# One picked field fewer, all dots two samples at a time, zeros, mask and context behind the tables

## The chip, the core and the metric

The kernel runs on one core of a Trainium2 chip. The time is the device time of one execution in microseconds (us). Engines are called as in the profile: PE (TensorE, its weight loads PEld), DVE (VectorE), ACT (ScalarE), POOL (GpSimd) and SP (SyncE, which here only issues transfers). L311 is line 311 of the kernel before.

## What is computed

A recommendation model: 32 embedding tables are looked up for each of 512 samples, all pairs of the 32 vectors are multiplied, and three layers follow. All data are float32.

```python
e = jnp.stack([tbl_0[ids[:, 0]], ..., tbl_31[ids[:, 31]]], axis=1)    # 512 x 32 x 256
dots = jnp.einsum('bnd,bmd->bnm', e, e)                               # 512 x 32 x 32
z = dots[:, iu, ju]                        # the 496 pairs i < j of each sample
h = jnp.concatenate([z, dense_ctx], axis=1)                           # 512 x 512
h = jnp.maximum(h @ W_top1 + b_top1, 0.0)                             # 512 x 512
h = jnp.maximum(h @ W_top2 + b_top2, 0.0)                             # 512 x 256
y = h @ W_top3                                                        # 512 x 1
```

The tables have 1000, 1250 or 12500 rows of 256 numbers, 1 KB a row.

## The kernel before

**Fetched and picked fields.** 26 of the 32 fields are fetched: POOL issues indirect DMAs (L278), each of which gathers 128 rows. In a quarter (128 samples) two fields, the "singles", take one gather each over all 128 samples, and the other 24 take six "quads" for each block of 32 samples, a quad being four fields of 32 samples. That makes 26 gathers a quarter and 104 in all. They go through a ring of 32 slots in `x`; a slot comes free when PE has transposed what is in it (semaphore `turned`).

The other six fields (`PICKED`, with tables of 1000 rows) are picked by matmul: SP loads the whole table in four parts of 256 KB (`load_part`, L224, into six slots of `loads`), ACT copies a part into a float32r `high` and, as it stands, into PSUM (`split_high`, L570, which counts `staged`), DVE makes the rest `low` (`split_low`, L641) and a 0/1 matrix `hot` from the ids for each chunk of 128 rows (`one_hot`, L631), and PE multiplies both with it (`pick`, L296: for each chunk two `high` and two `low` matmuls of 128 x 512, L311). After a chunk's `low` matmuls PE counts `hot_used`. `one_hot` of chunk i waits for `hot_used` at i - 3, as there are four `hot` slots, and `split_high` of part p waits for it at 2 (p - 3), as there are four `high` slots. `load_part` of part i waits for `staged` at i - 5. There are 24 parts; after the parts in `EARLY_PARTS` PE also turns one step.

**Turning.** A step (`turn`, L284) transposes two gathers (the last six go singly), two halves of 128 numbers each, on PE into one of two PSUM banks (L292), and ACT copies them into `xt` (`copy_turned`, L554; L551 for quads, L543 for singles). There are 55 steps. Picked values are copied into `xt` quarter by quarter by `copy_later` (L594).

**Dots.** A block is 32 samples, 16 blocks in all. `dots(b, half)` (L319) multiplies `xt` with itself, for half a block at a time, in two forms. For the blocks of tiles in `PAIRED` (tile 0, blocks 0 to 3) one matmul takes two samples, 64 columns by 64, of which only the two 32 x 32 squares on the diagonal are wanted (L345). For the others `group_dots` (L351) takes one sample to a matmul, 32 by 32 (L355). A float32 matmul stands twice in the trace. The results go into one of two PSUM banks; DVE copies the wanted pairs out under a mask (`keep_pairs`, L648, `copy_predicated` at L661) into `pairs`, which has been filled with zeros, and counts `pairs_ready`. `dots(b)` waits for `pairs_ready` at b - 1.

**Layers.** The blocks form tiles of 4, 4, 4, 2 and 2. When a tile's pairs are there, `lay_out` (L374, L388) brings them into the order of layer 1 by matmuls with an identity, DVE adds the context (`add_dense`, L665), and layers 1 to 3 follow (L400, L434) with ReLUs on DVE. The order of PE's work is written out by hand (L456 to L507): in the loop over blocks b, steps of block b are turned (`turn_next`, L450), the two halves of `dots(b - 1)` run with turns and pieces of layers (`layers_piece`) between them, and the rest of the block's steps follow.

**SP's order.** The rows to gather come first, then the table parts with the ids of each field; after part 12 the mask `kept` and the zeros for both `pairs` (1 MB each, L248 to L251); after part 18 the context `dense` (1 MB, L253); and, once all parts are staged, the weights w1 (1 MB) and w2 (0.5 MB) into the slots of `loads`, and three small vectors. Before its first masked copy DVE waits for `kept_loaded`, `dense_loaded` and all five of `weights_loaded`.

Of the kernel before, what the change touches and what calls it, by code (L numbers as in the profile page):

```python
# [9 lines left out]
I32 = mybir.dt.int32  # L10
# [10 lines left out]
PICKED = (1, 2, 4, 5, 6, 8)  # L21
# [51 lines left out]

PAIRED = (0,)
FIRST_BLOCK = tuple(sum(TILE_BLOCKS[:t]) for t in range(TILES + 1))

EARLY_PARTS = (12, 14, 16, 18, 20, 22)
# [14 lines left out]
def build(nc, tables, rows, picked, picks, row_of, kept, zeros, w1, dense, b1, w2, b2, w3, y):  # L92
# [6 lines left out]
    with ExitStack() as ctx:  # L99
# [28 lines left out]

        kept_sb = sb("kept_sb", [P, (DUO + 1) * FIELDS], I32)
# [93 lines left out]
        def _(sp):  # L223
# [17 lines left out]
            for i in range(1, n_parts):  # L241
                load_part(i)
                if i == PARTS - 1:
                    sp.dma_start(rows_in[:, first:], rows[:, first:]).then_inc(rows_loaded[1], 16)
                if i % PARTS == PARTS - 1 and i < n_parts - 1:
                    load_picks(i // PARTS + 1)
                if i == n_parts // 2:
                    sp.dma_start(kept_sb[:, :], kept).then_inc(kept_loaded, 16)  # L248
                    for to in range(2):
                        sp.dma_start(pairs[to][:, :, :].rearrange("p f g -> p (f g)"),  # L250
                                     zeros.to_broadcast([P, DUO * FIELDS * TILE_GROUPS])).then_inc(pairs_zeroed[to], 16)  # L251
                if i == n_parts * 3 // 4:
                    sp.dma_start(dense_sb[:, :], dense).then_inc(dense_loaded, 16)  # L253
# [3 lines left out]
            sp.dma_start(w2_sb, w2.rearrange("p (c n) -> p c n", c=n1)).then_inc(weights_loaded, 16)  # L257
            sp.dma_start(b1_sb[:, :], b1).then_inc(weights_loaded, 16)
# [24 lines left out]
        def _(pe):  # L283
# [35 lines left out]
            def dots(b, half):  # L319

                if half == 0:
                    pe.wait_ge(xt_ready, STEP_OF[first_gather(b) + BLOCK_QUADS - 1] + 1)
                    if b % QUARTER_BLOCKS == 0:
                        pe.wait_ge(later_ready, later_pieces(b // QUARTER_BLOCKS + 1))
                    if b == 0:
                        pe.wait_ge(last_picked_ready, 1)
                        if N_PICKED % 2:

                            pe.wait_ge(picked_ready, PICK_COPIES * (N_PICKED - 1) + 1)
                    if b >= 2:  # L330

                        pe.wait_ge(pairs_ready, b - 1)
                groups = range(half * BLOCK_GROUPS // 2, (half + 1) * BLOCK_GROUPS // 2)
                if TILE_OF[b] not in PAIRED:
                    for g in groups:
                        last_one = group_dots(b, g, dots_ps[b % 2])
                else:

                    wide = DUO * FIELDS
                    for g in groups:  # L340
                        for h in range(HALVES):
                            for u in range(GROUP // DUO):
                                first = b % RING * BLOCK + g * GROUP + u * DUO
                                ins = xt[:, h, first:first + DUO, :].rearrange("p s f -> p (s f)")
                                last_one = nc.tensor.matmul(  # L345
                                    dots_ps[b % 2][u * wide:(u + 1) * wide, g * wide:(g + 1) * wide],
                                    ins, ins, start=(h == 0), stop=(h == HALVES - 1))
                if half == 1:
                    last_one.then_inc(dots_done, 1)

            def group_dots(b, g, bank):  # L351
                for h in range(HALVES):
                    for s in range(GROUP):
                        ins = xt[:, h, b % RING * BLOCK + g * GROUP + s, :]
                        last_one = nc.tensor.matmul(  # L355
                            bank[s * FIELDS:(s + 1) * FIELDS, g * FIELDS:(g + 1) * FIELDS],
                            ins, ins, start=(h == 0), stop=(h == HALVES - 1))
                return last_one
# [15 lines left out]
            def lay_out(t):  # L374
# [8 lines left out]
                for s in range(GROUP):  # L383
                    for upper in (True, False):
                        begin = s * FIELDS + (UPPER if upper else 0)
                        for q in range(QUARTERS):
                            first = (s % DUO * FIELDS if t in PAIRED else 0) + q * COLS + (UPPER if upper else 0)
# [87 lines left out]
            for b in range(BLOCKS - 1):  # L475
                more = turn_next(b)
                if b <= TILE_BLOCKS[0] or b % TILE_BLOCKS[0] in (0, 3):

                    more = more and turn_next(b)
                for half in range(2):  # L480
                    if b > 0:
                        dots(b - 1, half)
                    layers_piece(b, half)
                    more = more and turn_next(b)
# [6 lines left out]
            for half in range(2):  # L491
                dots(b - 1, half)
# [137 lines left out]
        def _(dve):  # L630
# [17 lines left out]
            def keep_pairs(b, first=0, end=BLOCK_GROUPS, bank=None):  # L648
# [4 lines left out]
                else:  # L653
# [3 lines left out]
                places = slice(0, DUO * FIELDS) if t in PAIRED else slice(DUO * FIELDS, None)  # L657
                wide = DUO * FIELDS if t in PAIRED else FIELDS
                mask = kept_sb[:, places].rearrange("p (f g) -> p f g", g=1).to_broadcast([P, wide, end - first])
                source = dots_ps[b % 2 if bank is None else bank]  # L660
                nc.vector.copy_predicated(  # L661
                    pairs[t % 2][:, 0:wide, begin + first:begin + end], mask,
# [175 lines left out]
```

## Time and profile before

| | us |
|---|---|
| three runs | 241.34, 244.01, 247.70; median 244.01 |
| the profiled execution | 243.67 |
| its span, from the first to the last instruction | 241.9 |
| busy in the span: PE, PEld, ACT, DVE, POOL | 175.0, 138.7, 79.0, 58.6, 100.3 |

The mean clock granted to PE is 0.838 of full speed. A row of the timeline gives the start and the length of a group of like instructions on one engine, what they write and read, their count, and in brackets how long the engine stood idle before and what released it. "Remote" and "another core or an unknown queue" stand where no recorded event explains the release, "issue" where the engine waited for nothing that the profile shows. The ends of matmuls are modelled.

### The profile page before, as it was taken

How to read it: one execution, taken by the hardware profiler on the slowest of the kernel's cores; microseconds unless marked ns; L12 is line 12 of the kernel's file. 1: busy time of each engine (PE TensorE's matmuls, PEld its weight loads, DVE VectorE, ACT ScalarE, POOL GpSimd, SP SyncE). 2: the span in 40 equal slices, each digit the busy share in tenths (PEclk: the TensorE clock that was granted, in tenths of full speed). 3: DMA queues.
4: the chain of work that ended last, by engine and by line, in shares of the span. 5: the costliest groups of instructions: out<-in, count | busy, mean ns of one | idle time of the engine just before them, and what ended most of it. 6: DMA issues, size and time to landing. Idle time of an engine off the chain costs nothing.

```text
span 241.9 us, 6505 instructions
## 1 busy us (share of the span) xinstructions
PE 175.0 (72%) x2886; PEld 138.7 (57%) x2886; DVE 58.6 (24%) x133; ACT 79.0 (33%) x195; POOL 100.3 (41%) x110
## 2 busy tenths in 40 slices
PE   5962314099999959758577674667869688989785
PEld 5831203078888838546456452454649466878575
DVE  1922001078777301110110110000102011122033
ACT  3551302058887322334121113241212138322120
POOL 5777777100363564657434337453533440000000
PEclk9997555569999995985599889566897979999999
DMA  5999834236832932232211213222122120000000
GB/s 155 262 374 387 324 108 106 89 108 206 292 113 68 318 105 60 87 89 87 88 45 50 85 43 89 65 70 87 47 67 61 48 68 24 5 3 5 3 5 4
DMA packets 11070, 26.02 MB, mean 108 GB/s; under 512 B 3105, under 2 KB 4001, under 8 KB 10530
## 3 DMA queue, kind: packets, MB, share of 16 engines
q0 software_dynamic: 4992, 13.64, 18.5%
q1 hardware_dynamic: 6050, 11.97, 14.7%
q8 instruction: 23, 0.38, 0.6%
q14 instruction: 5, 0.04, 0.1%
HBM read 25.59 MB, written 0.00 MB: 106 GB/s over the span
## 4 chain that ended last, share of the span: by engine, by line
PE 59%; another core or an unknown queue 22%; issue 14%; DVE 2%; ACT 1%; POOL 0%; DVEq 0%; POOLq 0%; ACTq 0%
PE dots_ps L355 12%; PE h_ps L400 11%; PE turned_ps L292 10%; PE dots_ps L311 9%; PE laid_ps L311 8%; PE laid_ps L388 5%; PE dots_ps L345 2%; PE turned_ps L444 1%; DVE low L645 1%; PE h_ps L434 1%; DVE hot L638 1%; DVE pairs L661 0%; ACT xt L551 0%; PE dots_ps L400 0%
## 5 line engine op out<-in xcount | busy, mean ns | idle before, releaser
L278 POOL DMA_INDIRECT x<-tables,rows_sb x104 | 99.6, 958 | 98.3 <-PE turned_ps L292 73.4
L551 ACT COPY xt<-turned_ps 128x256 f32<-128x256 f32 x90 | 28.9, 381 | 96.8 <-PE turned_ps L292 92.9
L355 PE MATMUL dots_ps<-xt 128*32 128x32 f32 x1536 | 33.1, 207 | 24.5 <-issue 24.4
L292 PE MATMUL turned_ps<-ident,x 128*128 128x128 f32 x208 | 38.8, 316 | 4.7 <-issue 4.1
L355 PEld LDWEIGHTS dots_ps<-xt 128*32 128x32 f32 x1536 | 23.2, 116 | 33.0 <-issue 32.4
L311 PE MATMUL laid_ps<-hot,high 128*128 128x512 f32 x48 | 17.1, 474 | 24.4 <-issue 18.1
L292 PEld LDWEIGHTS turned_ps<-ident,x 128*128 128x128 f32 x208 | 27.8, 161 | 9.6 <-issue 5.6
L638 DVE TENSOR_SCALAR hot<-picks_sb,row_of_sb 128x512 fp32r<-128x512 int16 x48 | 22.7, 498 | 41.6 <-remote 29.2
L661 DVE COPY_PREDICATED pairs<-kept_sb,dots_ps 128x256 f32<-128x256 int32 (+3 forms) x17 | 8.6, 506 | 91.3 <-PE dots_ps L355 61.7
L575 ACT CAST high<-loads 128x512 fp32r<-128x512 f32 x24 | 15.2, 632 | 34.8 <-remote 27.2
L311 PEld LDWEIGHTS laid_ps<-hot,high 128*128 128x128 f32 x48 | 9.4, 216 | 29.5 <-issue 28.3
L345 PE MATMUL dots_ps<-xt 128*64 128x64 f32 x256 | 14.9, 273 | 4.9 <-issue 4.6
L400 PE MATMUL h_ps<-z,loads 128*128 128x128 f32 (+1 forms) x176 | 17.5, 267 | 0.4 <-issue 0.4
L400 PEld LDWEIGHTS h_ps<-z,loads 128*128 128x128 f32 (+1 forms) x176 | 15.4, 176 | 3.3 <-issue 3.0
L345 PEld LDWEIGHTS dots_ps<-xt 128*64 128x64 f32 x256 | 12.3, 180 | 7.6 <-issue 7.2
L645 DVE TENSOR_TENSOR low<-h_ps,high 128x512 fp32r<-128x512 f32 x24 | 16.3, 681 | 0.0
L579 ACT COPY h_ps<-loads 128x512 f32<-128x512 f32 x24 | 14.2, 594 | 6.1 <-DVE low L645 3.7
L311 PE MATMUL laid_ps<-hot,low 128*128 128x512 f32 x48 | 15.5, 452 | 0.0
L311 PE MATMUL dots_ps<-hot,high 128*128 128x512 f32 x48 | 13.1, 396 | 1.1 <-issue 1.1
L388 PE MATMUL laid_ps<-pairs,ident 128*32 128x128 f32 (+1 forms) x320 | 11.1, 296 | 2.5 <-DVE pairs L661 2.5
L311 PE MATMUL dots_ps<-hot,low 128*128 128x512 f32 x48 | 12.9, 390 | 0.0
L311 PEld LDWEIGHTS laid_ps<-hot,low 128*128 128x128 f32 x48 | 10.6, 223 | 2.9 <-issue 0.3
(46 smaller groups left out, 105.2 us busy)
## 6 DMA issues: line engine op xcount, KB each, us to landing
loads<-picked SPq DMA_DIRECT2D x24, 256.0 KB
pairs<-zeros SPq DMA_DIRECT2D x2, 1024.0 KB
x<-tables,rows_sb POOLq DMA_INDIRECT x104
dense_sb<-dense SPq DMA_DIRECT2D x1, 1024.0 KB, 5.6
loads<-w SPq DMA_DIRECT2D x1, 1024.0 KB
picks_sb<-picks SPq DMA_DIRECT2D x6, 128.0 KB, 3.2
loads<-w SPq DMA_DIRECT2D x1, 512.0 KB
rows_in<-rows SPq DMA_DIRECT2D x1, 92.0 KB
```

The source lines that it names most:

```text
L278: nc.gpsimd.indirect_dma_start(x[:, g % X_SLOTS, :], None, tables, bass.IndirectOffsetOnAxis(rows_sb[:, g:g + 1], 0)).then_inc(gathered[g ...
L292: last_one = nc.tensor.transpose(turned_ps[i % 2][:, to:to + P], x[:, g % X_SLOTS, h * P:(h + 1) * P], ident[:, UPPER:])
L311: last_one = nc.tensor.matmul(picked_ps[t % 2][h][:, :], split[part % SPLIT_SLOTS][:, begin:begin + P], hot[i % HOT_SLOTS][:, :], start=(i ...
L345: last_one = nc.tensor.matmul(dots_ps[b % 2][u * wide:(u + 1) * wide, g * wide:(g + 1) * wide], ins, ins, start=(h == 0), stop=(h == HALVE ...
L355: last_one = nc.tensor.matmul(bank[s * FIELDS:(s + 1) * FIELDS, g * FIELDS:(g + 1) * FIELDS], ins, ins, start=(h == 0), stop=(h == HALVES ...
L388: last_one = nc.tensor.matmul(laid_ps[t % 2][q * FIELDS:(q + 1) * FIELDS, s * wide:(s + 1) * wide], ident[:, begin:begin + FIELDS], pairs[ ...
L400: last_one = nc.tensor.matmul(out[part], weights[:, part], ins, start=start, stop=stop)
L551: return nc.scalar.copy(xt[:, :, begin:begin + BLOCK, o * QUAD:(o + 1) * QUAD], source.rearrange("p (h s f) -> p h s f", h=HALVES, f=QUAD))
L575: nc.scalar.copy(high[part % SPLIT_SLOTS][:, :], loads[:, part % PART_SLOTS, :]).then_inc(high_ready, 1)
L579: nc.scalar.copy(staged_ps[part % 2][:, :], loads[:, part % PART_SLOTS, :]).then_inc(staged, 1)
L638: nc.vector.tensor_scalar(hot[i % HOT_SLOTS][:, :], picks_sb[:, t, :], row_of_sb[:, c:c + 1], None, ALU.is_equal).then_inc(hot_ready, 1)
L645: nc.vector.tensor_tensor(low[part % SPLIT_SLOTS][:, :], staged_ps[part % 2][:, :], high[part % SPLIT_SLOTS][:, :], ALU.subtract).then_inc ...
```

## The change

Field 8 is no longer picked but fetched, as a third single: 5 picked fields, 20 parts, 27 gathers a quarter, 108 gathers and 57 steps in all. Four parts, not six, are followed by an early step. `PAIRED` goes: all dots take two samples to a matmul, the last block's too, so the mask, the masked copies and `lay_out` have one form. A block's dots run in one piece, with both pieces of layers behind them, and the order of turns around them is another. On SP, the mask and the first `pairs`' zeros are issued behind the last table part, and the context and the second zeros behind w2, ahead of the three small vectors.

```diff
-PICKED = (1, 2, 4, 5, 6, 8)
+PICKED = (1, 2, 4, 5, 6)
...
-PAIRED = (0,)
...
-EARLY_PARTS = (12, 14, 16, 18, 20, 22)
+EARLY_PARTS = (12, 14, 16, 18)
...
-                if i == n_parts // 2:
-                    sp.dma_start(kept_sb[:, :], kept).then_inc(kept_loaded, 16)
-                    for to in range(2):
-                        sp.dma_start(pairs[to][:, :, :].rearrange("p f g -> p (f g)"),
-                                     zeros.to_broadcast([P, DUO * FIELDS * TILE_GROUPS])).then_inc(pairs_zeroed[to], 16)
-                if i == n_parts * 3 // 4:
-                    sp.dma_start(dense_sb[:, :], dense).then_inc(dense_loaded, 16)
+
+            def load_zeros(to):
+                sp.dma_start(pairs[to][:, :, :].rearrange("p f g -> p (f g)"),
+                             zeros.to_broadcast([P, DUO * FIELDS * TILE_GROUPS])).then_inc(pairs_zeroed[to], 16)
+
+            sp.dma_start(kept_sb[:, :], kept).then_inc(kept_loaded, 16)
+            load_zeros(0)
 
             sp.wait_ge(staged, n_parts)
             sp.dma_start(w1_sb, w1.rearrange("p (c n) -> p c n", c=COLS)).then_inc(weights_loaded, 16)
             sp.dma_start(w2_sb, w2.rearrange("p (c n) -> p c n", c=n1)).then_inc(weights_loaded, 16)
+            sp.dma_start(dense_sb[:, :], dense).then_inc(dense_loaded, 16)
+            load_zeros(1)
             sp.dma_start(b1_sb[:, :], b1).then_inc(weights_loaded, 16)
...
-            def dots(b, half):
...
+            def dots(b):
...
+                for g in range(BLOCK_GROUPS):
+                    last_one = group_dots(b, g, dots_ps[b % 2])
+                last_one.then_inc(dots_done, 1)
 
             def group_dots(b, g, bank):
+
+                wide = DUO * FIELDS
                 for h in range(HALVES):
-                    for s in range(GROUP):
-                        ins = xt[:, h, b % RING * BLOCK + g * GROUP + s, :]
+                    for u in range(GROUP // DUO):
+                        first = b % RING * BLOCK + g * GROUP + u * DUO
+                        ins = xt[:, h, first:first + DUO, :].rearrange("p s f -> p (s f)")
                         last_one = nc.tensor.matmul(
-                            bank[s * FIELDS:(s + 1) * FIELDS, g * FIELDS:(g + 1) * FIELDS],
+                            bank[u * wide:(u + 1) * wide, g * wide:(g + 1) * wide],
                             ins, ins, start=(h == 0), stop=(h == HALVES - 1))
...
             for b in range(BLOCKS - 1):
                 more = turn_next(b)
-                if b <= TILE_BLOCKS[0] or b % TILE_BLOCKS[0] in (0, 3):
+                if b < FIRST_BLOCK[last - 1]:
 
                     more = more and turn_next(b)
-                for half in range(2):
-                    if b > 0:
-                        dots(b - 1, half)
-                    layers_piece(b, half)
-                    more = more and turn_next(b)
+                if b > 0:
+                    dots(b - 1)
+                layers_piece(b, 0)
+                more = more and turn_next(b)
+                layers_piece(b, 1)
                 while more:
                     more = turn_next(b)
                 layers_piece(b, 2)
```

## Rows read from the trace of the kernel before

**Rows 1.** The page, part 2: GB/s in 40 slices of 6.05 us
```profile
GB/s 155 262 374 387 324 108 106 89 108 206 292 113 68 318 105 60 87 89 87 88 45 50 85 43 89 65 70 87 47 67 61 48 68 24 5 3 5 3 5 4
```

**Rows 2.** Windows: PE, PEld, DVE, ACT, POOL busy (count), clock, DMA share, GB/s
```profile
30.00:36.00 6.00, 1.19 (x2) 0.50 (x2) 0.49 (x1) 0.00 (x0) 4.62 (x5) 0.50 0.39 113
...
77.70:86.00 8.30, 8.18 (x69) 6.89 (x69) 3.59 (x8) 4.29 (x15) 4.70 (x5) 1.00 0.76 260
...
15.40:48.00 32.60, 9.40 (x21) 5.20 (x20) 3.40 (x8) 4.31 (x9) 21.23 (x23) 0.59 0.63 219
```

**Rows 3.** Timeline of the picking stage: start, length, what, [idle before, releaser]
```profile
12.65 1.07 PE L311 MATMUL dots_ps<-hot,low 128*128 128x512 f32 x4
...
16.92 0.91 SPq L250 DMA_DIRECT2D pairs<-zeros  x2
...
20.69 0.49 DVE L638 TENSOR_SCALAR hot<-picks_sb,row_of_sb 128x512 fp32r<-128x512 int16 x1 [5.26 <-remote]
...
42.39 0.94 POOL L278 DMA_INDIRECT x<-tables,rows_sb  x1 [0.30 <-issue]
47.98 0.88 DVE L638 TENSOR_SCALAR hot<-picks_sb,row_of_sb 128x512 fp32r<-128x512 int16 x2 [8.02 <-remote]
48.08 0.62 ACT L575 CAST high<-loads 128x512 fp32r<-128x512 f32 x1 [7.49 <-remote]
```

**Rows 4.** Chain that ended last, in order of time: start, length, what
```profile
52.33 7.29 PE dots_ps L311 x32
...
84.18 0.87 PE turned_ps L292 x8
```

**Rows 5.** Timeline of PE: wide dots of blocks 0 to 3, [idle before, releaser]
```profile
85.17 1.95 PE L345 MATMUL dots_ps<-xt 128*64 128x64 f32 x46
...
93.61 3.40 PE L345 MATMUL dots_ps<-xt 128*64 128x64 f32 x64
...
97.31 0.98 PE L292 MATMUL turned_ps<-ident,x 128*128 128x128 f32 x5 [0.30 <-issue]
...
99.21 1.15 PE L345 MATMUL dots_ps<-xt 128*64 128x64 f32 x32
...
110.70 2.24 PE L345 MATMUL dots_ps<-xt 128*64 128x64 f32 x31
```

**Rows 6.** Timeline of PE: narrow dots from block 4 on
```profile
121.48 0.61 PE L355 MATMUL dots_ps<-xt 128*32 128x32 f32 x46
...
124.74 1.16 PE L400 MATMUL h_ps<-z,loads 128*128 128x128 f32 x8
...
194.60 0.19 PE L355 MATMUL dots_ps<-xt 128*32 128x32 f32 x1 [0.46 <-issue]
...
216.78 0.76 PE L355 MATMUL dots_ps<-xt 128*32 128x32 f32 x64
```

**Rows 7.** The page, part 5: gathers: busy, mean ns | idle, releaser
```profile
L278 POOL DMA_INDIRECT x<-tables,rows_sb x104 | 99.6, 958 | 98.3 <-PE turned_ps L292 73.4
```

**Rows 8.** Timeline of DVE: masked copies of blocks 0, 3, 4 and 9
```profile
92.01 0.72 DVE L661 COPY_PREDICATED pairs<-kept_sb,dots_ps 128x512 f32<-128x512 int32 x1 [6.98 <-PE dots_ps L345]
...
116.94 0.71 DVE L661 COPY_PREDICATED pairs<-kept_sb,dots_ps 128x512 f32<-128x512 int32 x1 [8.20 <-remote]
...
129.65 0.45 DVE L661 COPY_PREDICATED pairs<-kept_sb,dots_ps 128x256 f32<-128x256 int32 x1 [7.92 <-PE dots_ps L355]
...
194.89 0.44 DVE L661 COPY_PREDICATED pairs<-kept_sb,dots_ps 128x256 f32<-128x256 int32 x1 [7.33 <-PE dots_ps L355]
```

**Rows 9.** Windows of L400 alone (layers 1, 2), then L388 (lay_out)
```profile
129.65:194.89 65.24, 12.83 (x81) 11.42 (x82) 0.82 0.23 66
...
129.65:194.89 65.24, 3.52 (x64) 2.81 (x64) 0.82 0.23 66
```

**Rows 10.** Timeline of the SP queue: the first weight load
```profile
77.77 0.33 SPq L256 DMA_DIRECT2D loads<-w  x1
```

**Rows 11.** The page, part 6: KB each, median us from issue to landing
```profile
dense_sb<-dense SPq DMA_DIRECT2D x1, 1024.0 KB, 5.6
```

More of the change, by code:

```diff
@@ L126, in build @@
         w2_sb = weights[:, COLS * hid1:COLS * hid1 + n1 * hid2].rearrange("p (c n) -> p c n", c=n1)
-        kept_sb = sb("kept_sb", [P, (DUO + 1) * FIELDS], I32)
+        kept_sb = sb("kept_sb", [P, DUO * FIELDS], I32)
         pairs = [sb(f"pairs{i}", [P, DUO * FIELDS, TILE_GROUPS]) for i in range(2)]
@@ L317, in pick @@
                             last_one.then_inc(hot_used, 1)
-            def dots(b, half):
[L321 to L349, printed above, removed]
@@ new lines, in dots @@
+            def dots(b):
+                pe.wait_ge(xt_ready, STEP_OF[first_gather(b) + BLOCK_QUADS - 1] + 1)
+                if b % QUARTER_BLOCKS == 0:
+                    pe.wait_ge(later_ready, later_pieces(b // QUARTER_BLOCKS + 1))
+                if b == 0:
+                    pe.wait_ge(last_picked_ready, 1)
+                    if N_PICKED % 2:
+                        pe.wait_ge(picked_ready, PICK_COPIES * (N_PICKED - 1) + 1)
+                if b >= 2:
+                    pe.wait_ge(pairs_ready, b - 1)
+                for g in range(BLOCK_GROUPS):
+                    last_one = group_dots(b, g, dots_ps[b % 2])
+                last_one.then_inc(dots_done, 1)
@@ L386, in lay_out @@
                         for q in range(QUARTERS):
-                            first = (s % DUO * FIELDS if t in PAIRED else 0) + q * COLS + (UPPER if upper else 0)
+                            first = s % DUO * FIELDS + q * COLS + (UPPER if upper else 0)
                             last_one = nc.tensor.matmul(
@@ L490, in _ @@
             turn_next(b)
-            for half in range(2):
-                dots(b - 1, half)
+            dots(b - 1)
             layer1(last - 1, 0)
@@ L656, in keep_pairs @@
                 begin = (b - FIRST_BLOCK[t]) * BLOCK_GROUPS
-                places = slice(0, DUO * FIELDS) if t in PAIRED else slice(DUO * FIELDS, None)
-                wide = DUO * FIELDS if t in PAIRED else FIELDS
-                mask = kept_sb[:, places].rearrange("p (f g) -> p f g", g=1).to_broadcast([P, wide, end - first])
+                wide = DUO * FIELDS
+                mask = kept_sb[:, :].rearrange("p (f g) -> p f g", g=1).to_broadcast([P, wide, end - first])
                 source = dots_ps[b % 2 if bank is None else bank]
                 nc.vector.copy_predicated(
-                    pairs[t % 2][:, 0:wide, begin + first:begin + end], mask,
+                    pairs[t % 2][:, :, begin + first:begin + end], mask,
                     source[:, first * wide:end * wide].rearrange("p (g f) -> p f g", f=wide)).then_inc(pairs_ready, 1)
@@ L818 @@
         "row_of": np.arange(P * CHUNKS, dtype=np.float32).reshape(P, CHUNKS),
-        "kept": np.concatenate([np.tile(np.kron(np.eye(DUO, dtype=np.int32), kept), (GROUP // DUO, 1)),
-                                np.tile(kept, (GROUP, 1))], axis=1),
+        "kept": np.tile(np.kron(np.eye(DUO, dtype=np.int32), kept), (GROUP // DUO, 1)),
         "zeros": np.zeros((1, DUO * FIELDS * TILE // GROUP), np.float32),
```

## The prediction

> **What bounds the kernel now.** I read the page's part 2 first, for the stages. The DMA engines move most, 374 and 387 GB/s, in slices 2 and 3, little from slice 5 to 8, and next to nothing from slice 34 on [rows 1]. With the chain and the timeline behind it there are four stages: picking with a stall in it (to 48 us), picking that flows (48 to 84.2), dots with gathers beside them (84.2 to about 200), dots and layers without gathers (to the end).
>
> The stall came next. In the 32.6 us from 15.4 to 48.0 PE is busy 9.4 us and DVE and ACT less than 5 each [rows 2]. It is not the table loads that are late. `one_hot` of chunk 10 needs `hot_used` at 7, which chunk 6's low matmuls give; PE's record has them at 12.65, yet VectorE gets its release only at 20.69, and at 47.98 and 48.08 VectorE and ScalarE are let go together [rows 3], both by `hot_used`. So PE's completions reach the others late, the last by about 20 us. Two things go on meanwhile: the 2 MB of zeros, issued at 16.92, and gathers, the last of that series issued at 42.39 [rows 3]. From 30 to 36 us the DMA share is down to 0.39 and the stall goes on [rows 2]; it ends only after the gathers do.
>
> From 48 to 84.2 us PE sets the pace: four parts of one field take 7.29 us, 1.82 each, and at 84.18 the remaining turns begin [rows 4].
>
> From 84.2 us on I read PE's runs of dots, from the first matmul of a run to whatever PE does next. The four wide blocks (two samples to a matmul, 64 matmuls in the trace a block) take 6.5, 3.7, 3.9 and 5.8 us without what lies between their halves, 5.0 in the mean; block 1's run goes from 93.61 to 97.31 [rows 5] (the first and the last of the four blocks stand there too). The six narrow blocks with gathers beside them (4 to 9, 128 matmuls a block) take 7.2 us in the mean; the first half of block 4 goes from 121.48 to 124.74, a burst of 46 matmuls in 0.61 us and then a few at a time with pauses, and the last of block 9 starts at 194.60 [rows 6]. Without gathers a narrow half of 64 takes 0.76 us [rows 6]. So beside gathers a run of dots costs by its count of instructions more than by its columns.
>
> **The change part by part.**
>
> *One field less picked.* Four parts go, at 1.82 us each in the flowing stage [rows 4]: -7.3 us. It would be worth less if something other than PE held the picking there; PE's 8.18 busy us of 8.30 from 77.7 to 86.0 [rows 2] exclude that.
>
> *Four more gathers, two more turn steps* (108 and 57, after 104 and 55), and two steps fewer inside the picking (four early parts instead of six). A step of four transposes costs 0.44 us there (0.87 for two at 84.18 [rows 4]) and in the dots stage some 0.85 (0.98 for five transposes at 97.31 [rows 5] at most, 0.44 at least). So -0.9 and +4 x 0.85: +2.5 us, with +0.9 as the lower end. On POOL four gathers are 5 us (0.958 each and 0.30 before it [rows 3, 7]), hidden by its 98.3 us of idle time, 73.4 of it waiting for PE's turns [rows 7]; with that cover gone they cost +5.
>
> *Zeros and mask out of the stall.* Two 1 MB transfers at the 374 GB/s of that stretch [rows 1] are 5.6 us of DMA time. From below: nothing, as the release due at 13 us was late before the zeros were issued, and the stall lasts as long as the gathers. From above: all 32.6 us [rows 2]. I take -5.6, near the lower end, since the stretch from 30 to 36 us, when the zeros have landed, shows the stall unbroken.
>
> *All dots wide, a block's in one run.* Half the matmuls. Beside gathers 7.2 - 5.0 = 2.2 us a block, for the six narrow blocks 4 to 9: -13.2 us. Lower end, from the masked copies: narrow blocks 4 to 9 come (194.89 - 129.65) / 5 = 13.0 us apart, wide ones (116.94 - 92.01) / 3 = 8.3 [rows 8]; layers take (12.83 + 3.52) / 5 = 3.3 of a narrow one [rows 9], so 1.4 is left, -8. Upper end: -20, where eight blocks gain and the pauses go as well. I take -13.2, read from the dots themselves. After the gathers a wide half of 32 at 1.15 us [rows 5] stands against 0.76 [rows 6], +0.8 a block on six blocks, up to +5; narrow runs lose pauses there too, so I take 0 and keep the 5 for the range. Not interleaving turns inside a block moves the order of steps alone; the same steps wait for the same two banks.
>
> *The wider masked copy* takes 0.72 us for 0.45 [rows 8]. VectorE waits for PE before each of them, which hides the 0.27; only the two last, shorter ones lie on the path: +0.2.
>
> *Context and second zeros behind the weights.* The first masked copy waits for mask, context and all five weight loads; behind it on VectorE stand all later copies, additions and ReLUs, and PE waits for it before block 2's dots. The last of the weights now stands behind 3.5 MB on the SP queue, not 1.5. The weights' issue comes 6.4 us before the end of picking E (77.77 [rows 10] against 84.18 [rows 4]); 1 MB took 5.6 us to land [rows 11], so 3.5 MB land at most 19.6 us later, at E + 13.2. Block 0's copy stood at E + 7.8 (92.01 [rows 8]), block 2's dots at E + 15.0 (99.21 [rows 5]). Landing and a copy of 0.72 make E + 13.9: 1.1 us of cover is left. I take 0; if faster dots use up the cover, up to +4.
>
> The sum on the profiled execution's own 243.67 us (span 241.9 and 1.8 around it; the median of the runs shown, 244.01, is 0.3 more): 243.67 - 7.3 + 2.5 - 5.6 - 13.2 + 0.2 = 220.3, so **220 us**. Its own range, with the zeros at 0 to -11 and the dots at -20 to -5: 208 to 234.
>
> **The rivals.**
>
> 1. *The stall goes away with the zeros.* For it: they lie inside it, at the highest DMA rate [rows 1, 3]. Against it: it began before them and outlived them [rows 2, 3]. Picking would flow from PE's first picking matmuls, at about 6 us by 12.65 less three and a half parts [rows 3, 4]: 6 + 20 x 1.82 + 4 x 0.44 = 44, where the sum has 84.2 - 7.3 - 0.9 - 5.6 = 70.4. That is 26 less: 194 us. Gathers allow it: 108 x 1.25 = 135 us.
>
> 2. *Wide dots gain nothing.* The wide block 0 took 6.5 us from 85.17 [rows 5], nearly a narrow block's time. If they all run so, the 13.2 falls away: 233 us.
>
> 3. *The width sets the dots' time.* A mask throws away half of what a wide matmul computes. If the runs took by width what they take undisturbed, a block would need 2 x 1.15 us for 2 x 0.76 [rows 5, 6], +0.8 on twelve blocks, with nothing gained: 220 + 13.2 + 9.6 = 243 us. Against it: the pauses in narrow runs beside gathers [rows 6]. The Trainium skill gives this rival its rule: "TensorEngine Tiling (Array Packing)", section Theoretical Speedup, has up to 4x from packing a dimension of at most 32 but only 2x for one of at most 64. The trace agrees where no gathers run (0.76 against 1.15 us) and not beside them (7.2 against 5.0 a block).
>
> 4. *The stall moves to the weights.* Slower than before: 3.5 MB now come in one go just as the end of picking sets off gathers. If PE's completions then lag as they did from 15.4 to 48.0 us, that stall is paid a second time while the first stays: 220 + 32.6 = 253 us. It decides once gathers without a pause meet full DMA engines for some 10 us. Against it: from 77.7 to 86.0 us weights and gathers run together at 260 GB/s and a share of 0.76, and PE is busy throughout [rows 2].
>
> **How the numbers follow.** Forecast 0.50; rival 1 0.15; rival 2 0.17; rival 3 0.08; rival 4 0.10. The range leaves out rivals 3 and 4, 0.18 together, and reaches from a little under rival 1 to above rival 2: 192 to 238. Within 2%, about what a measurement of this kernel can tell from no change, is 239 to 249. Faster: 0.50 + 0.15 + 0.17, less 0.03 for the upper tails of the forecast and of rival 2: 0.79. Same: those tails, rival 3 and a little of rival 4: 0.12. Slower: the rest of rival 4, 0.09.
>
> **What would show it.** In the changed profile picking ends near 70 us (44 would be rival 1, 76 a stall of the old length); parts go at 1.82 us; wide blocks beside gathers take about 5 us and masked copies of blocks 4 to 9 come about 11 us apart; the first masked copy starts by E + 14; the part without gathers stays near 40 us. I am wrong if dots take over 6 us a block (rival 2), or if after the end of picking VectorE and ScalarE are again let go together long after PE's records (rival 4).

## The result and the profile after

The changed kernel took 234.17 us in the median of ten runs (229.69 to 238.24), the kernel before 242.71 (ten runs, 240.09 to 247.70): a ratio of 0.955, 95% interval 0.947 to 0.962. It is faster, but by 4.5% where 10% were forecast. The chips differ: the unedited kernel came out at 0.949 [0.941, 0.957] on a second chip and at 0.986 [0.973, 0.999] on a third, so each experiment below is given as a ratio to the kernel before on its own chip, and differences of a few per cent between chips decide nothing. These ratios leave disturbed runs out and need not be the quotient of the medians. The profiled execution took 232.6 us (span 230.5, mean clock 0.859).

Picking first. Timeline of the changed kernel (start, length, what, idle before and releaser), to be held against [rows 3]; dots are on L341 now, picking matmuls on L310, turns on L291, masked copies on L645:

```profile
23.76 0.49 DVE L623 TENSOR_SCALAR hot<-picks_sb,row_of_sb 128x512 fp32r<-128x512 int16 x1 [3.88 <-remote]
...
42.94 0.95 POOL L277 DMA_INDIRECT x<-tables,rows_sb  x1 [0.30 <-issue]
...
48.32 0.88 DVE L623 TENSOR_SCALAR hot<-picks_sb,row_of_sb 128x512 fp32r<-128x512 int16 x2 [7.32 <-remote]
48.41 0.62 ACT L560 CAST high<-loads 128x512 fp32r<-128x512 f32 x1 [6.79 <-remote]
...
66.44 0.33 SPq L253 DMA_DIRECT2D loads<-w  x1
...
83.54 0.72 DVE L645 COPY_PREDICATED pairs<-kept_sb,dots_ps 128x512 f32<-128x512 int32 x1 [9.86 <-PE dots_ps L341]
...
108.54 0.72 DVE L645 COPY_PREDICATED pairs<-kept_sb,dots_ps 128x512 f32<-128x512 int32 x1 [8.33 <-PE dots_ps L341]
...
124.49 0.72 DVE L645 COPY_PREDICATED pairs<-kept_sb,dots_ps 128x512 f32<-128x512 int32 x1 [5.50 <-PE dots_ps L341]
...
180.68 0.73 DVE L645 COPY_PREDICATED pairs<-kept_sb,dots_ps 128x512 f32<-128x512 int32 x1 [5.39 <-PE dots_ps L341]
```

The stall is still there without the zeros, and it ends when it ended before: DVE and ACT are let go together at 48.32 and 48.41, some 5 us after the last gather of the first series (42.94). Zeros only moved its beginning: in the kernel before VectorE's releases were late from 20.69 on [rows 3], here they are prompt until 18.79 and late from 23.76 on. The last five rows are the first weight load and the masked copies of blocks 0, 3, 4 and 9, as in [rows 10] and [rows 8]. The chain of the changed kernel:

```profile
41.00 7.33 another core or an unknown queue
...
66.91 3.65 PE dots_ps L310 x16
...
72.88 0.42 ACT xt L603
...
74.88 1.37 PE dots_ps L341 x41
76.24 0.65 issue
76.89 0.34 PE dots_ps L341 x4
77.23 1.08 issue
78.32 0.34 PE dots_ps L341 x4
```

Parts flow at 1.83 us (3.65 for two), and picking ends at 72.88 for 84.18: 11.3 us earlier. Then the lead shrinks and grows: 8.5 us at block 0's masked copy, 8.4 at block 3's, 5.2 at block 4's, 14.2 at block 9's, and 11.4 at the end. Blocks 4 to 9 gained 14.2 - 8.4 = 5.8 us from block 3's copy on, where the dots' term had 13.2. Block 0's wide dots run as 41 matmuls at once and then four at a time with pauses of 0.65 and 1.08 us.

The page's part 5 (busy, mean ns | idle before, releaser), to be held against [rows 7]:

```profile
L277 POOL DMA_INDIRECT x<-tables,rows_sb x108 | 103.6, 960 | 81.6 <-PE turned_ps L291 54.2
L341 PE MATMUL dots_ps<-xt 128*64 128x64 f32 x1024 | 47.7, 239 | 22.6 <-issue 19.5
```

From this I first took the dots for the term that failed: as if their runs had got shorter, and turns, `lay_out` and layers behind them had taken over the pauses. The experiments say otherwise.

### The profile page after: what moved, and what is told of

It reads as the page before. It is cut to its first block, busy times and chain, and to the rows that moved or that the text cites. A ratio compares the mean times of both kernels' runs of the same rounds, so it can differ in the third digit from the quotient of the medians.

```text
span 230.5 us, 4891 instructions
## 1 busy us (share of the span) xinstructions
PE 168.1 (73%) x2094; PEld 137.8 (60%) x2094; DVE 55.8 (24%) x121; ACT 73.0 (32%) x187; POOL 104.3 (45%) x114
## 4 chain that ended last, share of the span: by engine, by line
PE 65%; issue 15%; another core or an unknown queue 11%; ACT 3%; DVE 3%; DMA 2%; SPq 1%; DVEq 0%; ACTq 0%
PE dots_ps L341 21%; PE turned_ps L291 12%; PE h_ps L386 10%; PE dots_ps L310 10%; PE laid_ps L374 5%; PE laid_ps L310 5%; DMA row_of_sb<-row_of 2%; ACT xt L536 2%; DVE hot L623 1%; PE h_ps L420 1%; DVE low L630 1%; ACT xt L579 1%; DVE pairs L645 1%; ACT xt L528 0%
## 5 line engine op out<-in xcount | busy, mean ns | idle before, releaser
L277 POOL DMA_INDIRECT x<-tables,rows_sb x108 | 103.6, 960 | 81.6 <-PE turned_ps L291 54.2
L341 PE MATMUL dots_ps<-xt 128*64 128x64 f32 x1024 | 47.7, 239 | 22.6 <-issue 19.5
L341 PEld LDWEIGHTS dots_ps<-xt 128*64 128x64 f32 x1024 | 39.9, 150 | 31.8 <-issue 26.4
L291 PE MATMUL turned_ps<-ident,x 128*128 128x128 f32 x216 | 38.9, 314 | 8.3 <-issue 6.2
L291 PEld LDWEIGHTS turned_ps<-ident,x 128*128 128x128 f32 x216 | 28.0, 159 | 15.2 <-issue 10.3
L645 DVE COPY_PREDICATED pairs<-kept_sb,dots_ps 128x512 f32<-128x512 int32 (+2 forms) x17 | 12.1, 710 | 74.3 <-PE dots_ps L341 54.1
L310 PE MATMUL dots_ps<-hot,high 128*128 128x512 f32 x48 | 15.6, 447 | 16.8 <-issue 9.7
L310 PEld LDWEIGHTS dots_ps<-hot,high 128*128 128x128 f32 x48 | 9.7, 215 | 20.8 <-issue 19.1
L310 PE MATMUL dots_ps<-hot,low 128*128 128x512 f32 x48 | 14.6, 430 | 0.0
L310 PE MATMUL laid_ps<-hot,high 128*128 128x512 f32 x32 | 10.0, 425 | 5.5 <-issue 3.9
L374 PEld LDWEIGHTS laid_ps<-pairs,ident 128*32 128x32 f32 x320 | 9.9, 133 | 3.7 <-issue 2.1
L310 PEld LDWEIGHTS dots_ps<-hot,low 128*128 128x128 f32 x48 | 10.1, 211 | 2.5 <-issue 0.2
L386 PE MATMUL h_ps<-h,loads 128*128 128x128 f32 (+1 forms) x96 | 9.3, 255 | 1.5 <-issue 1.5
L310 PEld LDWEIGHTS laid_ps<-hot,high 128*128 128x128 f32 x32 | 5.7, 196 | 7.8 <-issue 5.0
```

The source lines that it names most:

```text
L277: nc.gpsimd.indirect_dma_start(x[:, g % X_SLOTS, :], None, tables, bass.IndirectOffsetOnAxis(rows_sb[:, g:g + 1], 0)).then_inc(gathered[g ...
L291: last_one = nc.tensor.transpose(turned_ps[i % 2][:, to:to + P], x[:, g % X_SLOTS, h * P:(h + 1) * P], ident[:, UPPER:])
L310: last_one = nc.tensor.matmul(picked_ps[t % 2][h][:, :], split[part % SPLIT_SLOTS][:, begin:begin + P], hot[i % HOT_SLOTS][:, :], start=(i ...
L341: last_one = nc.tensor.matmul(bank[u * wide:(u + 1) * wide, g * wide:(g + 1) * wide], ins, ins, start=(h == 0), stop=(h == HALVES - 1))
L374: last_one = nc.tensor.matmul(laid_ps[t % 2][q * FIELDS:(q + 1) * FIELDS, s * wide:(s + 1) * wide], ident[:, begin:begin + FIELDS], pairs[ ...
L386: last_one = nc.tensor.matmul(out[part], weights[:, part], ins, start=start, stop=stop)
```

## The experiments

**Parts undone, and parts alone.** The field change undone in the changed kernel:

```diff
-PICKED = (1, 2, 4, 5, 6)
+PICKED = (1, 2, 4, 5, 6, 8)
-EARLY_PARTS = (12, 14, 16, 18)
+EARLY_PARTS = (12, 14, 16, 18, 20, 22)
```

> Only the field change is undone: six fields picked, two gathered singly, six early turn steps; wide runs and the new order of loads stay. By the prediction's terms (four parts at 1.82 us, four more turn steps at 0.85, two early ones at 0.44) this is 7.3 - 2.5 = 4.8 us slower than the changed kernel's 234.2: about 239. Rival: the stall in the picking hides the parts that fall into it, and the four gathers that go away make the stage of dots shorter by more than their turn steps (1.25 us each on GpSimd): within 1 us of the changed kernel, 234.

Measured: 233.5 us, 0.931 [0.923, 0.939] of the kernel before. The changed kernel itself did not run on this chip; on three others it came to 0.949 to 0.986. So with the field put back the kernel is not slower, if anything faster. The prediction's term for the fields does not hold.

All dots one sample to a matmul:

```diff
-                    for u in range(GROUP // DUO):
-                        first = b % RING * BLOCK + g * GROUP + u * DUO
-                        ins = xt[:, h, first:first + DUO, :].rearrange("p s f -> p (s f)")
+                    for s in range(GROUP):
+                        ins = xt[:, h, b % RING * BLOCK + g * GROUP + s, :]
...
```

> Only the width is undone: every dot is one sample to a matmul (twice as many matmuls, half the mask's work), a block still in one run, fields and loads as in the changed kernel. By the prediction's term (2.2 us a block beside gathers, on ten blocks here, and up to -0.8 a block on the six without them) it is 17 to 22 us slower than the changed kernel: 251 to 256. By the theory that PE's pauses belong to the gathers and are shared out among whatever PE does in that time, the runs of dots get 2 us longer and turns, lay_out and layers shorter: 3 to 8 us slower, 237 to 242, with masked copies of blocks 4 to 9 about 12.5 to 13 us apart as before. Rival: the width alone sets it, and narrow is faster: 228.

Measured: 254.4 us, 1.020 [1.013, 1.028], by the ratios some 16 us above the changed kernel. My first theory, that the pauses are only shared out anew, falls; the prediction's price of 2.2 us a block comes close. The page's part 5 of this kernel:

```profile
L339 PE MATMUL dots_ps<-xt 128*32 128x32 f32 x2048 | 43.6, 219 | 46.0 <-issue 43.4
```

Twice the matmuls are busy no longer (43.6 for 47.7 us), but PE idles 46.0 us before them for 22.6. So beside gathers the pauses go by the number of PE's instructions.

The loads put back (mask and both zeros behind part 10, context behind part 15), in the changed kernel:

```diff
+                if i == n_parts // 2:
+                    sp.dma_start(kept_sb[:, :], kept).then_inc(kept_loaded, 16)
+                    load_zeros(0)
+                    load_zeros(1)
+                if i == n_parts * 3 // 4:
+                    sp.dma_start(dense_sb[:, :], dense).then_inc(dense_loaded, 16)
...
```

> Only the order of loads is undone: mask and both zeros after half of the parts, context after three quarters, as before the change. By the prediction's term the zeros cost 5.6 us inside the stall: 240. By the theory that the gathers alone make the stall, it ends with the gathers near 48 us as in both kernels, and the zeros at most slow the start of it: 0 to 3 us slower, 234 to 237. Rival: with 1.5 MB less behind the weights the first blocks of dots run better, and it is faster: 231.

Measured: 240.4 us, 0.961 [0.952, 0.969], 0.6 to 1.2% above the changed kernel on its first two chips. On the same chip the run with the field put back, which keeps the new order of loads, was 6.9 us faster. The order of loads was then also tried alone, in the kernel before (the reverse of this diff):

> Of the change, the order of loads alone: mask and first zeros behind the last table load, context and second zeros behind the weights, all else as in the kernel before. By the prediction's term 5.6 us faster than the kernel before: 0.977. By the theory that the stall in the picking ends when the first series of gathers does, near 48 us, whatever else is loaded, the zeros only move its beginning: 0 to 2.5 us faster, 0.99 to 1.0.

Measured: 250.6 us beside 250.7, a ratio of 0.999 [0.992, 1.006]. It is worth nothing that can be measured.

The dots alone (both edits above to the fields and the loads together), beside the changed kernel itself:

> The changed kernel itself, unedited, beside the next ones on one chip, as the base for comparisons with them: 4.5% under the kernel before.

> Of the change, the dots alone: all wide, a block's in one run, with six fields, six early turn steps and the loads of the kernel before. By the prediction's term this is 13.2 us faster than the kernel before (with the wider last copies 13.0), a ratio of 0.947. By the theory that the pauses only move to turns, lay_out and layers, 6 us faster: 0.975. Rival, after the run with six fields came out at 0.931 of the kernel before: the dots carry nearly the whole gain, and fields and loads add nothing: 0.955 or lower.

Measured: 233.6 us, 0.949 [0.941, 0.957], and 228.3 us, 0.927 [0.919, 0.934]. The dots alone beat the whole change on the same chip. Timeline of the kernel with the dots alone, masked copies of blocks 0, 4 and 9:

```profile
92.27 0.72 DVE L646 COPY_PREDICATED pairs<-kept_sb,dots_ps 128x512 f32<-128x512 int32 x1 [7.20 <-PE dots_ps L342]
...
127.05 0.73 DVE L646 COPY_PREDICATED pairs<-kept_sb,dots_ps 128x512 f32<-128x512 int32 x1 [5.46 <-remote]
...
184.07 0.73 DVE L646 COPY_PREDICATED pairs<-kept_sb,dots_ps 128x512 f32<-128x512 int32 x1 [5.37 <-PE dots_ps L342]
```

Held against the trace of the kernel before, which is of another chip, it starts at the same place (92.01 [rows 8]) and is 10.8 us ahead at block 9 and 12.8 at the end (span 229.1).

The fields alone, in the kernel before (the opposite of the first diff):

> Of the change, the fields alone: five picked, three gathered singly, four early turn steps; narrow and wide dots and the loads as in the kernel before. By the prediction's terms this is 7.3 - 2.5 = 4.8 us faster than the kernel before, 0.98 of it. By the theory that picking ends 8 to 10 us earlier but leaves 69 gathers for 61 and four turn steps more behind it, where a gather left takes 1.9 us with narrow dots, it is 4 to 8 us slower: 1.015 to 1.035.

Measured: 252.5 us beside 250.7, a ratio of 1.028 [1.014, 1.042], though the medians differ by 0.7% only. It is not faster, and by how much it is slower this chip leaves open. Its masked copies of blocks 0 and 9:

```profile
85.63 0.73 DVE L661 COPY_PREDICATED pairs<-kept_sb,dots_ps 128x512 f32<-128x512 int32 x1 [10.16 <-PE dots_ps L345]
...
198.10 0.44 DVE L661 COPY_PREDICATED pairs<-kept_sb,dots_ps 128x256 f32<-128x256 int32 x1 [7.53 <-PE dots_ps L355]
```

Against [rows 8], a trace of another chip, it is 6.4 us ahead at block 0, 3.2 behind at block 9, and 6.2 behind at the end (span 248.1 for 241.9).

**What a gather costs.** Sixteen gathers more, with no work for PE (the lines left out have POOL wait for the extra gather before, which shows no cost):

```diff
+EXTRA_FROM = 44
...
+                if g >= EXTRA_FROM and g % 4 == 3:
...
+                    nc.gpsimd.indirect_dma_start(
+                        extra[:, :], None, tables,
+                        bass.IndirectOffsetOnAxis(rows_sb[:, g:g + 1], 0)).then_inc(extra_done, 16)
...
```

> The changed kernel, unedited, as the base for the next three on one chip: 4.5 to 5% under the kernel before.

> The changed kernel with 16 gathers more (124 for 108), one behind every fourth from the 48th on, into a buffer that nobody reads: no transpose, dot or copy is added. By the prediction's step that GpSimd's idle time hides gathers (81.6 us of it in the changed kernel's profile) nothing changes: 233 to 235. By the theory that each gather holds PE up, at (12.0 - 6.3) / 6.75 = 0.85 us each from the run with plain loads: 16 x 0.85 = 13.6 us slower, 247.

Measured: 242.3 us (0.986) without and 261.6 us (1.061 [1.045, 1.077]) with them: 19.3 us, 1.2 us each. Part 5 of the page of the kernel with 16 more:

```profile
L280 POOL DMA_INDIRECT x<-tables,rows_sb x108 | 103.8, 961 | 88.0 <-PE turned_ps L302 59.8
L287 POOL DMA_INDIRECT extra<-tables,rows_sb x16 | 15.2, 949 | 4.9 <-issue 4.9
```

They keep POOL busy 15.2 us, and it still idles 88.0. Of these, 59.8 end with a turn of PE: the ring of buffers is full then, so PE does not lack a gather. The idle time hides no gather; each is paid at about its whole spacing of 1.25 us.

The field left out altogether, neither picked nor gathered:

```diff
-PICKED = (1, 2, 4, 5, 6)
+PICKED = (1, 2, 4, 5, 6, 8)
+N_DONE = N_PICKED - 1
-        n_parts = N_PICKED * PARTS
+        n_parts = N_DONE * PARTS
...
+            nc.vector.memset(later[:, :, N_DONE, :], 0.0)
+            nc.vector.memset(xt[:, :, 0:P, FIELDS - 1], 0.0)
...
```

> The changed kernel with field 8 neither picked nor gathered (zeros stand in its place, so y is changed): 104 gathers for 108, 55 turn steps for 57, four of them inside the picking as in the changed kernel. By the prediction's prices two turn steps of 0.85 us go: 1.7 us faster, 0.993 of the changed kernel. By the theory four gathers go as well, at 0.85 each: 5 us faster, 0.978. If the third single gather of each quarter costs more than that (27 gathers a quarter do not fill whole steps of two), 8 us or more: 0.965 or lower.

Measured: 234.6 us, 0.945 with a wide interval [0.912, 0.977], 7.7 us under the changed kernel on that chip. By the medians four gathers and two turn steps are worth more than the two steps alone (1.7 us); between 5 and 8 us the interval does not decide.

Plain loads from the 45th gather on (of 128 consecutive rows, not of those asked for):

```diff
+PLAIN_FROM = 44
...
-            for g in range(GATHERS):
+            for g in range(PLAIN_FROM):
...
+            for g in range(PLAIN_FROM, GATHERS):
+                sp.wait_ge(turned, STEP_OF[g - X_SLOTS] + 1)
+                sp.dma_start(x[:, g % X_SLOTS, :], tables[g * P:(g + 1) * P, :]).then_inc(plain[g % X_SLOTS], 16)
...
```

> From the 45th gather on, plain loads of as many bytes (128 consecutive rows of the tables, so not the rows asked for, which changes y) come by SyncE's queue into the same buffers at the same waits; GpSimd issues the first 44 only. By the theory that the gathers on GpSimd make PE pause and set the pace of the dots, blocks from the third on come 7 to 8.5 us apart for 12, and the time is 190 to 200. By the theory that PE's own work (turns, dots, layers) sets it and the pauses belong to these, or that the bytes do, nothing changes: 230 or more.

Measured: 183.9 us, 0.748 [0.740, 0.757]. Windows from 100 to 150 us (PE, PEld, DVE, ACT, POOL busy with counts, clock, DMA share, GB/s), of the changed kernel and of this one:

```profile
100.00:150.00 50.00, 36.37 (x430) 31.07 (x431) 5.72 (x13) 12.24 (x34) 27.03 (x29) 0.77 0.26 75
```

```profile
100.00:150.00 50.00, 46.00 (x860) 41.84 (x853) 11.07 (x24) 22.32 (x62) 0.00 (x0) 1.00 0.41 117
```

PE gets through 860 matmuls for 430, at a granted clock of 1.00 for 0.77, while more bytes arrive (117 GB/s for 75). Its page, part 5, of the dots:

```profile
L349 PE MATMUL dots_ps<-xt 128*64 128x64 f32 x1024 | 36.2, 226 | 5.7 <-ACT xt L536 2.4
```

The pauses are down from 22.6 to 5.7 us. Masked copies of blocks 3 to 9 come 6.3 us apart for 12.0, so beside the 6.75 gathers of a block PE loses 5.7 us, 0.85 us a gather, the lower clock included. The issuer and the order of the rows changed together here, and no run parts them. The Trainium skill ("DMA: Bandwidth & Descriptors", section SWDGE vs HWDGE vs iDMA) has GpSimd's descriptors computed by a program on GpSimd and those of SyncE's queue made in hardware, with no software in the loop; the run is in keeping with a difference between the two for PE, and does not show through what.

Half the bytes a row, as many gathers:

```diff
-                    x[:, g % X_SLOTS, :], None, tables,
+                    x[:, g % X_SLOTS, 0:DIM // 2], None, tables.rearrange("r (u d) -> (r u) d", u=2),
...
```

> Every gather fetches 512 bytes a row for 1024 (wrong halves of rows, and both transposes read the same half, so y is changed); as many gathers, rows, transposes and waits as in the changed kernel. If it is a gather's work on GpSimd or its 128 row requests that PE's pauses belong to, nothing changes: 230 to 236. If it is the bytes, the stall in the picking and the pauses get shorter: 205 to 218.

Measured: 231.0 us, 0.946 [0.937, 0.954], about as the changed kernel. It is not the bytes.

Two steps more inside the picking:

```diff
-EARLY_PARTS = (12, 14, 16, 18)
+EARLY_PARTS = (10, 12, 14, 16, 17, 18)
```

> The changed kernel with six turn steps inside the picking (behind parts 10, 12, 14, 16, 17, 18) for four, one number. In the runs so far the time from the end of picking to the last gather is 1.64 to 1.76 us for each gather that is still to be issued then (with wide dots), whatever else was edited, so two steps and four gathers more inside the picking should give 4 x 1.67 us back for 0.9 us of picking: 5.8 us faster, 228. By the prediction's prices (a step 0.44 us in the picking, 0.85 behind it, the gathers hidden) it is 0.8 us faster: 233.

Measured: 229.2 us, 0.939 [0.930, 0.949]: by the ratios on the first two chips 2 to 4 us under the changed kernel, between the two figures. The last gather comes at 182.3 for 185.8 us, but the rule of 1.67 us a gather overstates what reaches the end.

**The stall.** One gather for each finished part during the picking:

```diff
+PACE_FROM = 4
...
+                if PACE_FROM <= g < PACE_FROM + N_PICKED * PARTS:
+                    pool.wait_ge(hot_used, PART_CHUNKS * (g - PACE_FROM + 1))
```

> Of the gathers during the picking only, from the fifth on, one is issued per finished part (GpSimd waits for the count of PE's finished chunks) where 32 are issued back to back. By the theory that PE's completions reach the other engines late as long as gathers follow each other without a pause, the stall of some 30 us goes away: parts flow at 1.8 to 2.2 us from about 6 us on, picking ends between 42 and 52 us where it ended at 72.9, and the time is 205 to 216. Rival 1: the stall comes from the loads or from the program's own waits: it stays, picking ends at 70 or later, 232 or more. Rival 2: the gathers that were held back are missing behind the picking, and the stage of dots gets longer by what the picking gains (24 gathers at 1.25 us are 30 us, less the slots that are already full): 225 to 234 with picking ended before 55 us.

Measured: 232.1 us, 0.928 [0.921, 0.935]. Chain of this kernel:

```profile
5.65 7.94 PE dots_ps L313 x32
13.59 7.29 PE laid_ps L313 x32
20.88 7.25 PE dots_ps L313 x32
...
42.67 1.86 PE dots_ps L313 x8
...
47.23 30.35 another core or an unknown queue
...
78.30 3.38 PE dots_ps L344 x63
```

Picking flows from 5.65 to 44.5 us without a stall, so gathers issued back to back made it. Four parts take 7.25 to 7.29 us with a gather to each, as they did in the kernel before with none (7.29 us at 52.33 [rows 4]): such a gather costs PE nothing that shows. And behind the picking, where the other gathers follow without a pause, it comes all the same, for 30.35 us. Timeline of this kernel:

```profile
55.53 0.37 PE L344 MATMUL dots_ps<-xt 128*64 128x64 f32 x1 [0.45 <-issue]
...
72.29 0.95 POOL L280 DMA_INDIRECT x<-tables,rows_sb  x1 [0.30 <-issue]
...
77.60 1.20 ACT L539 COPY xt<-turned_ps 128x256 f32<-128x256 f32 x4 [30.37 <-remote]
77.74 0.72 DVE L648 COPY_PREDICATED pairs<-kept_sb,dots_ps 128x512 f32<-128x512 int32 x1 [32.38 <-remote]
```

PE's last dots of block 0 are done at 55.9; the masked copy gets its release at 77.74, 22 us later, and 5.5 us after the last gather of the series. That copy waits for the weights too, but ScalarE's copy at 77.60 waits for PE's turns alone, and the first step of these was done by 58.8. The time is that of rival 2 of the expectation; what took the gain back is the stall itself, in a new place.

Sixteen buffers for 32, without and with that pace:

```diff
-X_SLOTS = 32
+X_SLOTS = 16
```

> The changed kernel with 16 gather buffers for 32, one number. By the theory that the stall lasts as long as gathers follow each other without a pause, the series has 16 gathers: it ends near 22.5 us for 42.9, the stall near 28 for 48.3, and picking ends 18 to 20 us earlier, at 53 to 55. As fewer gathers lie ready then, the first four blocks of dots come 12 us apart for 8.5, which gives most of it back: 4 to 10 us faster than the changed kernel, 0.955 to 0.98 of it. Rival: the stall's length has nothing to do with the gathers, it ends at 48 again, and with fewer ahead the kernel is 10 or more us slower.

> One gather per finished part during the picking, as in the paced run, and 16 gather buffers besides. In the paced run picking ended at 44.5 us, and the stall came behind it instead (47.2 to 77.6) while 26 gathers followed each other without a pause. With 16 buffers there is no such series: by the theory the stall is gone from both places, the first masked copy comes near 53 us for 77.7, blocks come 11 to 12 us apart from there, and the time is 10 to 20 us under the changed kernel, 0.92 to 0.96 of it. Rival: a debt of PE's is paid in any case, as the same 108 gathers have to be issued: no faster than the paced run, 0.98 to 1.0.

Measured: 226.1 us, 0.916 [0.904, 0.929], and 217.8 us, 0.885 [0.878, 0.892]; 7.5 and 15.8 us under the changed kernel on that chip. Timeline with 16 buffers, without the pace:

```profile
22.54 0.95 POOL L277 DMA_INDIRECT x<-tables,rows_sb  x1 [0.30 <-issue]
22.87 0.49 DVE L623 TENSOR_SCALAR hot<-picks_sb,row_of_sb 128x512 fp32r<-128x512 int16 x1 [1.64 <-remote]
```

The series ends at 22.54 for 42.94, and no late release follows 22.87. With the pace as well, the first masked copy comes at 56.15, and there is no stall in either place. The two runs price a gather again: by the last picking matmul, 23.5 and 31.0 us earlier, 23 gathers were issued for 39, so 16 more were left, and 16.0 and 15.2 us of the gain were lost behind it, about 1 us each.

**Eight fields picked**, on top of both:

```diff
-PICKED = (1, 2, 4, 5, 6)
+PICKED = (1, 2, 4, 5, 6, 8, 10, 14)
-EARLY_PARTS = (12, 14, 16, 18)
+EARLY_PARTS = (12, 14, 16, 18, 20, 22, 24, 26, 28, 30)
```

> One gather a part and 16 gather buffers as in the fastest run so far, and eight fields picked for five, none gathered singly (96 gathers for 108), ten early turn steps for four. By the rule of 1.67 us a gather that is left at the end of picking: picking ends 24.5 us later, at 69, and 24 gathers fewer are left (61 for 85), 40 us less: 203 to 206, about 0.94 of the run with 16 buffers and one gather a part. By the prediction's prices (7.3 us a field more, 0.85 us a turn step less) it is slower than that run by 15 to 20 us: 233 to 238.

Measured: 212.0 us, 0.868 [0.860, 0.877], the fastest of the kernels that gather with GpSimd. Picking ends at 69.1 as expected; the 61 gathers behind it take 111.8 us, 1.83 each where 1.67 was assumed, so the gain over the run before it is 2%, not 6.

## Why the prediction came out as it did

**The failed step is "one field less picked" with "four more gathers", -7.3 and +2.5 us.** Alone they make the kernel slower, by 2.8% [1.4, 4.2]. Pairs on two other chips that differ by the fields and the order of loads, itself worth nothing, agree: 5.3 us between the changed kernel and the dots alone, 6.9 between the runs with the loads and with the field put back. Picking matmuls (duration, first and last start) of the changed kernel and of the dots alone on one chip, then of the kernel before and of the fields alone:

```profile
L310 PE MATMUL dots_ps<-hot,low x48: 389/389/625, 6.9 to 75.8; 128*128 128x512 f32 x48
```

```profile
L311 PE MATMUL laid_ps<-hot,low x48: 389/392/632, 15.6 to 83.8; 128*128 128x512 f32 x48
```

```profile
L311 PE MATMUL laid_ps<-hot,low x48: 389/392/628, 15.5 to 83.8; 128*128 128x512 f32 x48
```

```profile
L311 PE MATMUL dots_ps<-hot,low x48: 387/389/628, 6.8 to 74.2; 128*128 128x512 f32 x48
```

The first half, that picking ends earlier, held: 8.0 and 9.6 us. The second term failed twice. The text had four gathers "hidden by its 98.3 us of idle time", and a gather costs 0.85 to 1.2 us there however long POOL idles. And it counted four more of them, where eight more are left behind the picking: by its end POOL had issued 43 of 104 before and 39 of 108 after, since two early turn steps less free four slots less. Eight at 1.2 us and four turn steps at the prediction's 0.85 are 13 us, where 2.5 stood. On the one chip the stretch behind the picking got 13.9 us longer, (235.0 - 75.8) - (229.1 - 83.8), against the 8.0 gained; across two chips the fields alone show 15.8, (248.1 - 74.2) - (241.9 - 83.8), against 9.6. What the odd 27 gathers a quarter add to that is open.

**Zeros, -5.6 us: nothing** (0.999). The lower end given for this term was right. Its reason, that the stall lasts as long as the gathers do, holds for the stall's end (48.32 for 47.98), not for its beginning: in the run of this part alone the last picking matmul came 5 us earlier, at 78.8 for 83.8, with as many gathers issued. Where that is lost behind it, traces of different chips cannot tell, and the cause stays open.

**Dots, -13.2 us: right in kind, too small.** Alone they bring 0.927, 16 to 20 us of 246.5, 12.8 in single profiles. That runs go by the count of PE's instructions beside gathers is shown by the run with narrow dots. Behind the gathers a wide block of the changed kernel takes 2.08 us at 206.52, where two narrow halves take 1.52 [rows 6]. The text took 1.15 us for half a wide block from a row at 99.21, a stretch with gathers; so the +0.8 a block that it set to nothing is near 0.6 there, and is contained in the 0.927.

The three parts alone multiply to 0.927 x 1.028 x 0.999 = 0.952, against 0.955 measured. As they come from three chips, with intervals of about 1% each, this excludes a large effect between them, but not one of 2%. In microseconds the fields missed by 10 to 12 and the zeros by 6, and the dots gave some 5 back: 11 to 13 over the sum of 220.3, and the profiled 232.6 is 12.3 over it. That it is no further off is in part luck: the surplus of the dots, whose size the text had too small, hid 5 of 16 to 18 us.

**The loads behind the weights** cost nothing, as forecast: the first masked copy was released by PE at E + 10.7 (83.54 - 72.88). The cover is thin: where block 0's dots were done sooner, in the runs with plain loads and with eight fields, the copy's releaser was the last weight load.

**The rivals.** Rival 1 (194 us) fell, the stall outlived the zeros. Rival 2's 233 us is the time that came, by chance: its mechanism fell, as wide dots gain 7%. Rival 3 fell with the narrow dots, 16 us slower. The Trainium skill's rule that it went with ("TensorEngine Tiling (Array Packing)", section Theoretical Speedup: up to 4x for at most 32, up to 2x for at most 64) would have narrow dots no slower; beside gathers the trace disagrees (46.0 us of pauses for 22.6). Rival 4 did not occur here, but the paced run has a stall of its size behind the picking, 30.35 us. Its condition, gathers that meet full DMA engines, is not what keeps it going: by the page of that run the DMA engines moved 411 and 360 GB/s up to 52 us and 114 at most from there on, and the stall lasted until the gathers had paused.

## What to carry to other kernels

Idle time of an engine is no cover for a transfer that it issues, if the issue itself slows the engine that is the bound: ask what the engine that sets the time does while the transfer is issued, and price it by a run that only adds some. When a stage is shortened, count what it was hiding (here four gathers and two steps that moved behind it). Gathers cost least beside few, long matmuls and at a pace below the full rate: one a part and half the buffers took 11.5% off the kernel before, with eight picked fields 13%, where the change took 4.5%.

## What the runs showed of the hardware

Held against the ends in PE's records, which are modelled, PE's completions reached DVE and ACT up to 22 us late while gathers followed each other every 1.25 us, and the last came some 5 us after the series had ended; with one gather every 1.8 us, beside eight picking matmuls each, none was late. In the same conditions PE issues some 45 short matmuls at once and then a few at a time, with pauses of 0.4 to 1.1 us, and the granted clock of such a stretch is 0.77 in the mean, between 0.50 as in the stall [rows 2] and 1.00 as with plain loads. Halving the bytes of each gather changes nothing that can be measured; having SyncE load as much, in consecutive rows, takes the pauses before the dots from 22.6 to 5.7 us. What joins GpSimd's gathers to PE's issue and completions was not settled. The Trainium skill ("Runtime: NRT & Kernel Launch", section Instruction fetch mechanics) has the sequencer fetch the next instructions while it runs, at a cost that is mostly hidden; whether that fetch is what the gathers hold up, no run here shows.
